# Latent attention: probabilities times latents with 64-column weights, two heads in the two column halves of the array

### Which function is being tuned?

```python
c_q = h_t @ W_DQ + b_DQ
c_kv = h_t @ W_DKV + b_DKV          # 32 latents of a token, shared by all heads
q_c = (c_q @ W_UQ + b_UQ) ...       # 8 heads
k_c = (c_kv @ W_UK + b_UK) ...
v_c = (c_kv @ W_UV + b_UV) ...
...                                 # rotary parts q_r, k_r
scores = jnp.einsum('bhsd,bhtd->bhst', q, k) * scale
attn = jax.nn.softmax(scores, axis=-1)
o = jnp.einsum('bhst,bhtd->bhsd', attn, v_c)
return o.transpose(0, 2, 1, 3).reshape(b, s, N_HEADS * D_K) @ W_O + b_O
```

### What was edited?

The latent weights lose their zero blocks: a tile row is now ones, latents, ones (3 blocks of 32), and a matmul takes 64 neighbouring columns of it, (latents, ones) or (ones, latents). A head writes 64 partitions of the bank instead of all 128; the matmuls of two heads that stand in opposite halves of the partitions follow each other. Row sums and contexts then lie in blocks of 32 partitions, so that their copies and multiplies are four of 32 partitions instead of two of 64. The copy of the latents writes 32 columns a tile instead of four times 32. The steps of the next normalisation stand at the same places, counted in pairs of heads.

```diff
-    FRONT_AT = {2: 0, 5: 1, 8: 2, 11: 3}
+    PAIRS = NH // 2
+    WIDE = 3 * L
+    FRONT_AT = {1: 0, 3: 1, 5: 2, 7: 3}
...
-        lat = st.sbuf("lat", [P, TPC, VAR * (P + L)])
+        lat = st.sbuf("lat", [P, TPC, WIDE])
...
+        def context_rows(half, e):
+            return slice((2 * half + e) * L, (2 * half + e + 1) * L)
+
+        def sums(b, half, e):
+            return bank[4 + 2 * b + e][context_rows(half, 1 - e), :]
...
-                nc.gpsimd.memset(lat_v[:, :, 0:2, 2 * L:3 * L], 1.0)
-                nc.gpsimd.memset(lat_v[:, :, 1:3, 3 * L:4 * L], 1.0)
+                nc.gpsimd.memset(lat[:, :, 0:L], 1.0)
+                nc.gpsimd.memset(lat[:, :, 2 * L:WIDE], 1.0)
...
                     act.wait_ge(ctx_ready, c * SEQ + b + 1)
-                    nc.scalar.activation(rsum[0:P // 2, b, :], bank[4 + 2 * b][P // 2:P, :], ACT.Copy)
-                    nc.scalar.activation(rsum[P // 2:P, b, :], bank[5 + 2 * b][0:P // 2, :], ACT.Copy).then_inc(rsum_ready, 1)
+                    for r in range(4):
+                        half, e = divmod(r, 2)
+                        op = nc.scalar.activation(rsum[r * L:(r + 1) * L, b, :], sums(b, half, e), ACT.Copy)
+                    op.then_inc(rsum_ready, 1)
...
-                    nc.vector.tensor_tensor(lat_v[:, :, :, 0:L],
-                                            bcast(bank[1][:, 0:TPC * L].rearrange("p (t c) -> p t c", c=L), 2, VAR),
-                                            bcast(bcast(cuts["b_dkv"], 1, VAR), 1, TPC),
-                                            ALU.add).then_inc(lat_copied, 1)
+                    nc.vector.tensor_tensor(lat[:, :, L:2 * L],
+                                            bank[1][:, 0:TPC * L].rearrange("p (t c) -> p t c", c=L),
+                                            bcast(cuts["b_dkv"], 1, TPC), ALU.add).then_inc(lat_copied, 1)
...
-                        for e, rows in enumerate((slice(0, P // 2), slice(P // 2, P))):
+                        for r in range(4):
+                            half, e = divmod(r, 2)
+                            rows = context_rows(half, e)
...
-                    for n in range(SEQ * NH):
-                        b, h = divmod(n, NH)
-                        g, e, j = h // 4, h // 2 % 2, h % 2
-                        if h == 0:
+                    for n in range(SEQ * PAIRS):
+                        b, pair = divmod(n, PAIRS)
+                        g, e = divmod(pair, 2)
+                        if pair == 0:
...
                         for kt in range(2):
-                            v = 2 * e + j
-                            mm = nc.tensor.matmul(bank[4 + 2 * b + e][:, g * S:(g + 1) * S],
-                                                  lat[:, 2 * b + kt, v * P:(v + 1) * P],
-                                                  probs[:, (2 * b + kt) * HP + h // 2, h % 2 * S:(h % 2 + 1) * S],
-                                                  start=g == 0 and j == 0 and kt == 0, stop=g == HG - 1 and j == 1 and kt == 1)
-                        if h == NH - 1:
+                            for half in range(2):
+                                h = g * 4 + 2 * half + e
+                                mm = nc.tensor.matmul(bank[4 + 2 * b + e][half * 2 * L:(half + 1) * 2 * L, g * S:(g + 1) * S],
+                                                      lat[:, 2 * b + kt, (1 - e) * L:(3 - e) * L],
+                                                      probs[:, (2 * b + kt) * HP + h // 2, h % 2 * S:(h % 2 + 1) * S],
+                                                      start=g == 0 and kt == 0, stop=g == HG - 1 and kt == 1)
+                        if pair == PAIRS - 1:
                             mm.then_inc(ctx_ready, 1)
```

More of the change, by code:

```diff
@@ L2118, in l3_attention @@
     HG = NH // 4
-    VAR = 4
+    PAIRS = NH // 2
+    WIDE = 3 * L
     QUERY_BANKS = (0, 2, 3)
-    FRONT_AT = {2: 0, 5: 1, 8: 2, 11: 3}
+    FRONT_AT = {1: 0, 3: 1, 5: 2, 7: 3}
     with Stage(nc, "l3a") as st:
@@ L2173, in l3_attention @@
         done = st.sem("done")
-        lat_v = lat[:, :, :].rearrange("p t (v w) -> p t v w", v=VAR)
+        def context_rows(half, e):
+            return slice((2 * half + e) * L, (2 * half + e + 1) * L)
+        def sums(b, half, e):
+            return bank[4 + 2 * b + e][context_rows(half, 1 - e), :]
         with nc.Block() as block:
@@ L2185, in _ @@
                 nc.gpsimd.memset(selmax[:, :, :], 0.0).then_inc(const_ready, 1)
-                for m in (lat, gmat, cq, key, negT):
+                for m in (gmat, cq, key, negT):
                     nc.gpsimd.memset(m[tuple(slice(None) for _ in m.shape)], 0.0).then_inc(const_ready, 1)
-                pool.wait_ge(const_ready, 6)
+                pool.wait_ge(const_ready, 5)
                 for part in range(3):
@@ L2192, in _ @@
                                             channel_multiplier=1).then_inc(const_ready, 1)
-                    pool.wait_ge(const_ready, 7 + part)
-                nc.gpsimd.memset(lat_v[:, :, 0:2, 2 * L:3 * L], 1.0)
-                nc.gpsimd.memset(lat_v[:, :, 1:3, 3 * L:4 * L], 1.0)
+                    pool.wait_ge(const_ready, 6 + part)
+                nc.gpsimd.memset(lat[:, :, 0:L], 1.0)
+                nc.gpsimd.memset(lat[:, :, 2 * L:WIDE], 1.0)
                 nc.gpsimd.tensor_copy(identb[:, :], k.ident[:, :]).then_inc(const_ready, 1)
+                pool.wait_ge(const_ready, 9)
+                nc.gpsimd.memset(cq[L:QA, :], 1.0).then_inc(const_ready, 1)
                 pool.wait_ge(const_ready, 10)
-                nc.gpsimd.memset(cq[L:QA, :], 1.0).then_inc(const_ready, 1)
-                pool.wait_ge(const_ready, 11)
                 nc.gpsimd.memset(key[L + R:KA, :], 1.0).then_inc(const_ready, 1)
@@ L2244, in _ @@
                 act.wait_ge(loaded, 16)
-                act.wait_ge(const_ready, 12)
+                act.wait_ge(const_ready, 11)
                 norm_act_square(nc, act, ns, 1, cen[:, :], sq[:, :])
@@ L2256, in _ @@
                 dve.wait_ge(loaded, 16)
-                dve.wait_ge(const_ready, 12)
+                dve.wait_ge(const_ready, 11)
                 for h in range(NH):
@@ L2346, in _ @@
                 pe.wait_ge(folded, NH + 1)
-                pe.wait_ge(const_ready, 12)
+                pe.wait_ge(const_ready, 11)
                 def front(step, c):
@@ L2421, in chunk @@
                     pe.wait_ge(done, c + 1)
-                    for n in range(SEQ * NH):
-                        b, h = divmod(n, NH)
-                        g, e, j = h // 4, h // 2 % 2, h % 2
-                        if h == 0:
+                    for n in range(SEQ * PAIRS):
+                        b, pair = divmod(n, PAIRS)
+                        g, e = divmod(pair, 2)
+                        if pair == 0:
                             pe.wait_ge(exp_done, c * UNITS + (b + 1) * SU)
                         if not last and n in FRONT_AT:
-                            if n == 2:
+                            if n == 1:
                                 pe.wait_ge(exp_done, (c + 1) * UNITS)
```

### Where does the old version spend its time?

One profiled execution on the slowest core, in us unless ns is written; L12 is line 12 of the kernel. 1 busy time (PEld: TensorE's weight loads), 2 busy tenths in 40 slices (PEclk: granted clock), 3 DMA queues, 4 the chain that ended last, 5 costly groups with the idle time before them and its releaser, 6 DMA issues. The chain is left out here.

```text
span 6758.0 us, 74695 instructions
## 1 busy us (share of the span) xinstructions
PE 5342.4 (79%) x22732; PEld 3272.6 (48%) x22780; DVE 3429.3 (51%) x7051; ACT 2356.2 (35%) x3851; POOL 1392.3 (21%) x1996
## 2 busy tenths in 40 slices
PE   7988889879999996799999830000688999997998
PEld 4444444546565655466666620000344666665555
DVE  5565656554545454211111479999434444335665
ACT  4555656324444441344544310000123333332221
POOL 2222222222222221111111125555102000000000
PEclk8988989879999996899999765555788999998999
DMA  1000000000000000000000120000100000000000
GB/s 44 1 1 1 1 1 1 2 3 0 0 0 0 0 0 28 0 0 0 0 0 0 52 109 0 0 0 0 40 11 9 0 0 0 0 0 11 0 0 25
DMA packets 16328, 57.58 MB, mean 9 GB/s; under 512 B 2128, under 2 KB 2384, under 8 KB 15184
## 3 DMA queue, kind: packets, MB, share of 16 engines
q1 hardware_dynamic: 16208, 56.11, 2.2%
HBM read 34.61 MB, written 21.50 MB: 8 GB/s over the span
## 5 line engine op out<-in xcount | busy, mean ns | idle before, releaser
L1951 PE MATMUL l2o_ps<-l2o_o,l2a_w 128*128 128x512 f32 x32 | 17.6, 677 | 832.0 <-DMA l2o_o<-l2a_o_scratch 817.6
L1467 PE MATMUL l1f_ps<-l1f_w_hg,l1f_w 128*128 128x512 f32 x1152 | 517.5, 592 | 0.0
L1391 DVE SCALAR_TENSOR_TENSOR l1f_wy<-l1f_ps,l1f_w,l1f_gs 128x512 f32<-128x512 f32 x128 | 96.1, 751 | 679.7 <-PE l1f_ps L1467 679.7
L1951 PEld LDWEIGHTS l2o_ps<-l2o_o,l2a_w 128*128 128x128 f32 x32 | 5.9, 206 | 842.4 <-DMA l2o_o<-l2a_o_scratch 818.3
L1286 ACT ACTIVATE l1f_w_hg<-l1f_ps,l1f_w 128x512 f32<-128x512 f32 x576 | 385.0, 693 | 74.0 <-PE l1f_ps L1467 62.2
L517 POOL TENSOR_TENSOR l0a_ga<-l0a_ga,l0a_y 128x512 f32<-128x512 f32 x128 | 169.7, 1327 | 798.0 <-ACT l0a_ga L430 660.2
L1467 PEld LDWEIGHTS l1f_ps<-l1f_w_hg,l1f_w 128*128 128x128 f32 x1152 | 218.1, 189 | 218.3 <-issue 207.3
L1131 PE MATMUL l1a_ps<-l1a_probs,l1a_vm 128*128 128x256 f32 x1024 | 309.0, 384 | 0.0
L1813 ACT ACTIVATE l2r_prod<-l2r_v 128x128 f32 (+1 forms) x64 | 27.9, 438 | 761.7 <-DVE l2r_states L1803 696.3
L970 DVE TENSOR_REDUCE l1a_mx<-l1a_ps 128x2 f32<-128x512 f32 (+1 forms) x384 | 232.4, 682 | 91.5 <-PE l1a_ps L1073 91.5
L2406 PE MATMUL l3a_ps<-l3a_qe,l3a_key 128*128 128x512 f32 x512 | 264.8, 599 | 16.5 <-ACT l3a_negT L2231 16.5
(11 more groups left out here) (508 smaller groups left out, 12632.0 us busy)
## 6 DMA issues: line engine op xcount, KB each, us to landing
x<-in_x SPq DMA_DIRECT2D x1, 4096.0 KB, 12.3
l2a_v_scratch<-l2p_v SPq DMA_DIRECT2D x16, 256.0 KB, 2.0
l2a_q_scratch<-l2p_q SPq DMA_DIRECT2D x16, 256.0 KB, 2.3
l2a_k_scratch<-l2p_k SPq DMA_DIRECT2D x16, 256.0 KB, 2.6
l2r_k<-l2a_k_scratch SPq DMA_DIRECT2D x8, 512.0 KB, 8.1
l2r_v<-l2a_v_scratch SPq DMA_DIRECT2D x8, 512.0 KB, 13.6
l2r_q<-l2a_q_scratch SPq DMA_DIRECT2D x8, 512.0 KB, 15.6
l2a_o_scratch<-l2r_q SPq DMA_DIRECT2D x8, 512.0 KB, 4.9
```

The costliest lines, as they stand in the source:

```text
L1467: mm = nc.tensor.matmul(bank[4 + e % 2][:, :], w2[:, e, j, :], hg[:, e % 2, j, :], start=j == 0, stop=j == FT - 1)
```

### How long did it take before?

| | |
|---|---|
| time, median of 3 runs | 6765.26 us (6760.82 to 6766.43) |
| profiled execution, its span | 6758.0 us |
| TensorE busy in it | 5342.4 us (79%) |
| VectorE, ScalarE, GpSimd busy | 3429.3, 2356.2, 1392.3 us |
| stretch 5200 to 6153 us (this stage but its ends) | TensorE 930.4 of 953.0 us, granted clock 1.00 |

### What happened to the run time?

The kernel now needs 1.1% less time.

The changed kernel takes 6688.69 us (median of 4 runs, 6683.56 to 6696.64) against 6763.32 us before (now also the median of 4 runs): ratio 0.9892, 95% interval 0.9879 to 0.9905, 74.6 us less.

The account below looks back on a forecast made before the run. TensorE, hardly idle in this stage, was taken to set the end. Overlap 85 us less 20 us of waits gave 65 us, up to about 95 with full halving; 70 was taken: 6695 us, range 6660 to 6750.

Parts of the forecast that it names:

- Column halves overlap: Context matmuls (probabilities times latents): column halves run at once, 236 us become about 151, 85 less; at full halving 118 less.
- The chain of copies, reciprocal and multiplies: Ahead of the output matmul: grows 2.6 us against 1.38 us slack; TensorE waits 1.2 us in 15 chunks, 2.6 last: 20 us.
- The way to the other side: Context matmuls: fp32 passes in the column halves run one after the other, only the longer chain left, 6785 us; slower 0.16.

### Why was the prediction right?

The main cause of the 74.6 us is that matmuls in opposite column halves of the array run at the same time. With the same 64-column matmuls all sent to one half, the context matmuls covered 236.5 us and the kernel took 6796.69 us; sent to alternating halves, they cover 136.1 us and it takes 6688.69 us, 108 us less. Step by step from the kernel before to the changed one, with the length of the stage in the traces (TensorE's first matmul of it to the end of the last); the changed kernel's time was measured apart, beside 6763.32 us for the kernel before:

| step | time, us | difference | stage, us | difference |
|---|---|---|---|---|
| kernel before | 6760.37 | | 1000.4 | |
| row sums and contexts in four pieces instead of two | 6779.91 | +19.5 | 1020.5 | +20.2 |
| and the rest of the change, but all 64-column matmuls in one half | 6796.69 | +16.8 | 1036.5 | +16.0 |
| and the heads in both halves (the changed kernel) | 6688.69 | -108.0 | 933.0 | -103.5 |

The stage is 67.4 us shorter. The rest of the 74.6 us lies outside it or between executions: the four times of the changed kernel spread over 13 us.

- *Column halves overlap, and the size of it can be read from row halves in another stage (0.64 of the time, 85 us; 118 us at a full halving).* Right in kind, a little small in size. The ratio measured is 136.1 / 236.3 = 0.58, 100 us less. The 0.64 compared lengths of groups, in which the tail of the last record counts; from each group's start to the next (1715.27, 1715.59 and 1716.14) the same row halves give 0.32 against 0.55 us, about 0.6. With nothing in between, in the last chunk, it is nearer to a half: 64 records take 7.13 us there, against 14.03 us in one half.
- *The chain of copies, reciprocal and multiplies has 1.38 us of slack, grows by 2.6 us and makes TensorE wait 20 us in all.* Right: the chain alone, put on the kernel before, cost 19.5 us; taken away from the changed kernel it freed 22.3 us. The recorded wait went from 6.1 to 26.2 us. In an ordinary chunk the forecast was 1.2 us: a trip grew by 1.19 us with the chain alone, and shrank by 1.25 us when it was taken from the changed kernel. In the last chunk the forecast was 2.6 us: the wait grew by that with the chain alone (6.1 to 8.7 us), but by 5.4 us in the changed kernel (to 11.5). There the two sequences' contexts come 3.45 us apart (ScalarE starts to copy their row sums at 6073.01 and 6076.46), while VectorE needs 6.2 us for each, so the second reciprocal starts only when the first multiplies have ended, as VectorE's timeline of the last chunk shows:

```profile
6075.43 3.35 DVE L2295 RECIPROCAL l3a_rsum<-l3a_rsum 128x512 f32<-128x512 f32 x1 [23.45 <-ACT l3a_rsum L2225]
6078.81 2.79 DVE L2299 TENSOR_TENSOR l3a_ctxT<-l3a_ps,l3a_rsum 32x512 f32<-32x512 f32 x4
6081.64 3.35 DVE L2295 RECIPROCAL l3a_rsum<-l3a_rsum 128x512 f32<-128x512 f32 x1
```

- *Terms that the sum did not have:* with the chain already longer, the 64-column matmuls all in one half cost 16.8 us more than the full ones. In the traces 12 us of it is 0.80 us in each of 15 chunks, much of it at the borders between 64-column and 128-column matmuls, where the steps of the next normalisation stand between the context matmuls. The Trainium skill, "TensorEngine Tiling (Array Packing)", section "Key Properties", says that a change of the tiling mode drains the engine; the trace fits it, with those 0.80 us a chunk, though no run changes the borders alone. Another 3.8 us stand once at the head of the stage, at the lower clock (1.2 GHz).
- *The way to the other side, fp32 passes of the halves one after the other, 6785 us:* this is the kernel with all matmuls in one half, 6796.69 us. It was the right danger, too low by about the terms just named.

The measured interval leaves 64 to 82 us of gain, so the 6 us between the predicted and the measured time have no cause to name. That the sum came so near is partly luck: the overlap was larger than the row halves suggested (100 us for 85), and the terms that the sum did not have, 16 us in the traces, took about as much back.

### What carries over to other kernels?

Where weights are half zeros, place two heads in the two column halves and alternate between them matmul by matmul: the same matmuls in blocks of eight a half kept only 12 us of the gain over the kernel before. Count the borders with full-width matmuls as a likely cost (0.80 us a chunk here, not separated by a run), and look at what reads the result: pieces of 32 partitions instead of 64 doubled the copies and multiplies, which gave back 20 us here because that chain had only 1.38 us of slack. Then ask what the engine behind will wait for once TensorE is quicker; here VectorE's 6.2 us a sequence (of two in a chunk) became the limit in the last chunk.

### What did the runs show of the hardware that was not expected?

TensorE takes matmuls of the free half ahead of earlier ones that wait for the busy half. The changed kernel's trace names a case: L2368 is one fp32 matmul of two records into the lower half (its result lies in the lower 64 partitions), and the context matmuls (L2442) stand behind it in the program. Two of their records start before L2368's second one:

```profile
5573.80 0.64 PE L2368 MATMUL l3a_ps<-l3a_n,l3a_w 128*64 128x512 f32 x1
5573.81 0.65 PE L2442 MATMUL l3a_ps<-l3a_probs,l3a_lat 128*64 128x256 f32 x2
5574.28 0.59 PE L2368 MATMUL l3a_ps<-l3a_n,l3a_w 128*64 128x512 f32 x1
```

With all context matmuls in the lower half no record overtakes there. The look-ahead is only a few records long: with eight matmuls of one half followed by eight of the other (two records each), each border saved 0.81 us, about four records of 0.21 us. The Trainium skill, "TensorE: Matmul & The Clock Gate", section "Part 3: Packing small matmuls — row/col tiling", says that matmuls start and end strictly in program order; by that a border could save one record, so here the measurement decides against it, for fp32 matmuls in column halves. The four are worked out from these times.

A weight load of 64 fp32 columns was recorded with 136 ns against 190 ns for 128, and with both heads in one half this changed nothing in the time of the matmuls (236.5 against 236.3 us, with 0.0 us of idle time ahead of them in both): the loads lie under them.
